# Two moves inside the pair body of a cross-attention kernel: the scaling of the previous pair's output on POOL, and the adding of the output halves on DVE

### What does this kernel compute?

```python
a = _layer_norm(audio_kv, ln_gamma, ln_beta)
Q = (hidden_states @ Wq.T).reshape(B, Tt, HEADS, HEAD_DIM).transpose(0, 2, 1, 3)
K = (a @ Wk.T).reshape(B, Ta, HEADS, HEAD_DIM).transpose(0, 2, 1, 3)
V = (a @ Wv.T).reshape(B, Ta, HEADS, HEAD_DIM).transpose(0, 2, 1, 3)
scores = jnp.einsum('bhtd,bhsd->bhts', Q, K) * scale
...
attn = jax.nn.softmax(scores, axis=-1)
out = jnp.einsum('bhts,bhsd->bhtd', attn, V)
out = out.transpose(0, 2, 1, 3).reshape(B, Tt, D)
out = out @ Wo.T
return hidden_states + jnp.tanh(gate) * out
```

### What was edited?

In DVE's body, `o_add(k, 0)` moves from ahead of the accumulations of the second half to behind them and behind the two `k_low`. In POOL's body, `o_scale(k - 1)` moves from behind the two `p_low` of the second half to ahead of them. No instruction is added or removed, and every wait keeps its value.

```diff
@@ DVE body
                 subtract(k, 1, 1)
                 if begun:
                     inverse_sums(k - 1)
-                o_add(k, 0)
                 accumulate_both(k, b, j, 1, kind)
                 if not last:
                     k_low(k, 0)
                     k_low(k, 1)
+                o_add(k, 0)
                 column_sums(k, 0)
@@ POOL body
                 if kind == "prepare":
                     for i in range(KT // 2):
                         x_low(b, i, (b + 1) % 2)
+                if begun:
+                    o_scale(k - 1)
                 p_low(k, 1, 0)
                 p_low(k, 1, 1)
-                if begun:
-                    o_scale(k - 1)
```

### What did one profiled run look like?

The page is one execution under the profiler, slowest core; times in us unless marked ns, Lnnn a source line. Parts: engine busy times, 40 slices in busy tenths (PEclk is TensorE's granted clock), DMA queues, the critical chain, the costliest instruction groups (busy, mean ns, idle before and its releaser), DMA issues.

```text
span 2694.2 us, 29043 instructions
## 1 busy us (share of the span) xinstructions
PE 2187.1 (81%) x8960; PEld 1695.7 (63%) x8960; DVE 1712.4 (64%) x2257; ACT 1129.9 (42%) x1578; POOL 1476.4 (55%) x809
## 2 busy tenths in 40 slices
PE   6877778778788787787877878878878778787786
PEld 5666566666666566666666666666656666566664
DVE  7666666666556666666665665656766557666665
ACT  5544534335343354433533435334353334443341
POOL 6877844447444464545645456445564455644444
PEclk9988889889898898988988989889888889898897
DMA  6545344332343323523224333244332442333321
GB/s 231 189 160 191 120 150 146 125 139 80 112 159 116 133 82 110 181 100 128 99 95 179 114 115 119 88 165 138 107 110 96 150 157 88 110 111 126 110 84 59
DMA packets 137175, 341.59 MB, mean 127 GB/s; under 512 B 56576, under 2 KB 57600, under 8 KB 136192
## 3 DMA queue, kind: packets, MB, share of 16 engines
q1 hardware_dynamic: 137088, 340.33, 36.1%
HBM read 288.89 MB, written 51.38 MB: 126 GB/s over the span
## 4 chain that ended last, share of the span: by engine, by line
issue 40%; POOL 38%; PE 13%; DVE 6%; ACT 2%; DMA 1%; POOLq 1%; SPq 0%; ACTq 0%; DVEq 0%
POOL p_lo L925 19%; POOL prob L929 8%; POOL r_b L936 3%; POOL prob L931 3%; DVE xy L764 2%; POOL o_lo L940 2%; PE pj L438 2%; PE pj L442 2%; PE pj L440 2%; PE sc L357 1%; POOL a_lo L959 1%; PE sc L358 1%; DVE prob L719 1%; PE sc L390 1%; PE sc L394 1%
## 5 line engine op out<-in xcount | busy, mean ns | idle before, releaser
L925 POOL TENSOR_TENSOR p_lo<-prob,p_hi 128x1024 fp32r<-128x1024 f32 x256 | 614.1, 2410 | 1050.3 <-ACT p_hi L552 1050.3
L357 PE MATMUL sc<-qt,kt 128*128 128x512 f32 x512 | 260.5, 509 | 378.4 <-issue 284.7
L571 ACT COPY o_tmp<-pv 64x512 f32<-64x512 f32 x128 | 74.4, 581 | 932.6 <-PE pv L383 932.5
L694 DVE TRANSPOSE_TENSOR_REDUCE mq<-sc 128x32 f32<-128x1024 f32 x256 | 310.5, 1237 | 194.1 <-PE sc L358 191.8
L442 PE MATMUL pj<-a_hi,w_lo 128*128 128x512 f32 x1024 | 407.5, 398 | 0.0
L440 PE MATMUL pj<-a_lo,w_hi 128*128 128x512 f32 x1024 | 405.5, 396 | 0.0
L438 PE MATMUL pj<-a_hi,w_hi 128*128 128x512 f32 x1024 | 401.2, 392 | 4.6 <-issue 1.7
L759 DVE TENSOR_TENSOR o<-pv,o_tmp 64x512 f32<-64x512 f32 x128 | 88.2, 689 | 497.8 <-POOL r_b L936 495.8
L357 PEld LDWEIGHTS sc<-qt,kt 128*128 128x128 f32 x512 | 125.1, 244 | 431.9 <-issue 397.6
L764 DVE SCALAR_TENSOR_TENSOR xy<-sc,tg_b,xy 128x1024 f32 (+1 forms) x256 | 317.5, 1275 | 47.5 <-PE sc L394 45.3
L719 DVE TENSOR_TENSOR prob<-sc,m_b 128x1024 f32<-128x1024 f32 x256 | 301.5, 1219 | 4.4
(11 more groups left out here) (88 smaller groups left out, 3892.2 us busy)
## 6 DMA issues: line engine op xcount, KB each, us to landing
w_hi<-kept_hi SPq DMA_DIRECT2D x225, 512.0 KB, 3.6
w_lo<-kept_lo SPq DMA_DIRECT2D x225, 512.0 KB, 4.5
cx<-in_ctx SPq DMA_DIRECT2D x32, 512.0 KB, 5.9
xy<-in_xT SPq DMA_DIRECT2D x32, 512.0 KB, 6.8
kept_hi<-w_hi SPq DMA_DIRECT2D x32, 512.0 KB, 5.1
kept_lo<-w_lo SPq DMA_DIRECT2D x32, 512.0 KB, 5.9
out_y<-xy SPq DMA_DIRECT2D x7, 2048.0 KB, 7.3
w_raw<-in_wq SPq DMA_DIRECT2D x8, 512.0 KB, 4.2
```

The source lines that it names most:

```text
L357: pe.matmul(sc[:, s], kt[:, h, 0, cols], qt[:, h, 0], start=True, stop=False)
L694: dve.tensor_reduce(out=mq[:, 2 * i:2 * i + 2], in_=sc[:, 2 * i:2 * i + 2].rearrange("p s (b j) -> p s b j", j=32), op=ALU.max, axis=mybir ...
L925: pool.tensor_tensor(p_lo[:, 2 * i:2 * i + 2], prob[:, h, 2 * i:2 * i + 2], f32(p_hi[:, 2 * i:2 * i + 2]), ALU.subtract).then_inc(pl_done, 1)
```

### How fast was the old version?

| what | value |
|---|---|
| median of the timed executions | 2690.53 us |
| the profiled execution, its own time | 2696.05 us |
| its span in the trace | 2694.2 us |
| PE busy | 2187.1 us (81%) |
| DVE busy | 1712.4 us (64%) |
| POOL busy | 1476.4 us (55%) |
| ACT busy | 1129.9 us (42%) |
| mean granted clock of PE | 0.891 |
| DVE idle ahead of `o_add` (L759) | 497.8 us, most of it ended by POOL's `r_b` (L936) |
| PE idle ahead of the first product of scores (L357) | 378.4 us |
| POOL idle ahead of `p_low` (L925) | 1050.3 us, ended by ACT's `p_hi` |

### What was predicted before the run?

The prediction took a loop across DVE, POOL and PE to bound plain pairs; savings of 374, 70 and 30 us, less 2 us a batch, sum to 460 us, so 2230 us, with 8 chances in 10 between 2160 and 2330.

### Faster or slower?

The edit saved 19.2% of the run time.

The kernel after takes 2172.45 us (median of four executions, 2169.93 to 2175.74) where the kernel before took 2690.36 us beside it: a ratio of 0.8076 with a 95% interval of 0.8062 to 0.8091, 518 us less. The span of the traced execution fell from 2694.2 to 2172.2 us.

A forecast was written before the change was run, and what follows sets the result against it.

The forecast's parts named there:

- The loop from POOL over DVE to PE: In a plain pair, DVE and PE wait on POOL's late scaling; PE's 6.76 us wait before the scores should vanish.
- The price on POOL: On POOL, scaling ahead of p_low makes p_low slip by 0.4 us, within slack before the value products.
- The clock: Behind PE's wait, half a plain pair runs at granted clock 0.85; full clock saves another 2.0 to 2.4 us.
- A plain pair: A plain pair falls from 40.9 us to about 32, with PE then nearly full.
- The sum over the pairs: Plain pairs 374 us, prepare and switch pairs 70, first batch 30, less 2 a batch for row statistics: 460 us saved.
- The batch ends: Prepare and switch pairs of seven later batches, also waiting on transposes and row preparation: 5 us saved each, 70 us.
- The feared case: Late inverse sums make o_scale hold value products and PE, some 0.5 us net per pair: 2725 us; slower given 0.02.

### Why was the prediction right, and where it was off?

**Main cause.** In a plain pair PE stood idle for 6.8 us because its next scores needed work of DVE (accumulations and the remainders of K) that stood behind `o_add`, the adding of the output halves. `o_add` waited 7.72 us for the scaling of the pair before, which POOL had behind two remainders of 2.4 us each. The change takes that wait away: PE's idle time fell by 383.6 us (507.1 to 123.5), and its products took 138.4 us less, as the granted clock rose from 0.891 to 0.985. Together that is the 522 us of the traced span. With POOL's move alone the kernel took 2238.8 us, with DVE's alone 2349.6 us: the two moves cut one and the same loop, so their gains of 453.5 and 342.8 us don't add, and the second is worth 66 us on top of the first (2238.8 to 2172.5).

**The loop from POOL over DVE to PE: right.** The prediction said that PE's wait ahead of the scores would vanish. It did in the plain pairs: 6.76 us became 0, and the remainders of K were done 1.5 us before PE needed them. The page "PSUM — Partial Sum Buffer" of the Trainium skill, section "Engine vs sequencer instructions", states that the queues of ScalarE, VectorE and GpSimdE are strict FIFO. The traces agree: in the kernel before, accumulations whose products PE had ended by 1426.7 started only at 1433.80, behind `o_add`, and POOL's scaling, whose inverse sums were there at 1425.5, stood behind both remainders of the probabilities until 1431.8.

**The price on POOL: right.** The first remainder of the probabilities was said to slip by 0.4 us within slack. It started 1.43 us behind the end of r_b (1236.96 against 1235.53), and before 0.89 us (1426.36 against 1425.47): a slip of 0.5 us. It ended at 1239.38, and the value products that read it started at 1244.03, 2.9 us behind the scores, where some 3 us had been forecast. So there were 4.6 us to spare.

**The clock: right.** Its cost was put at 2.0 to 2.4 us a pair, from a half of a pair at a granted 0.85 beside one at 1.00. With the old order kept and PE's gap filled by products that nobody reads, the kernel took 2613.8 us instead of 2692.3; the plain pairs without row statistics lost 2.3 us on average, and one of 40.9 us lost 2.7. Products of 512 columns started 0.427 us apart behind the wait and 0.227 us apart at full clock, the two levels of 1.2 and 2.4 GHz. The page "TensorE: Matmul & The Clock Gate" of the Trainium skill, section "HAM oscillation — how this bites in real kernels", describes this pattern, a wait in each turn of a loop that starts the next turn cold; the trace agrees.

**A plain pair: near.** One of 40.9 us was to fall to about 32; it fell to 31.1, PE being busy 30.89 us of it.

**The sum over the pairs: 58 us too small, half in the plain pairs and half at the batch ends.** The lengths of the pairs follow from the starts of the spread of the first head's maxima (L713) in the two traces. For the plain pairs of the later batches the prediction counted 360 us: 42 pairs of 8.9 us, less 14 us for row statistics. They lost 391.2 us. There are 43 of them, since the last batch prepares no other and so has seven, and with row statistics they went from 40.5 to 31.4 us on average, 9.1 us each. Two misses partly cancel here: the pair it was worked out from, of 40.9 us, is longer than the average, and it fell further than forecast. The sixth pair of a batch, given 2 us for row statistics, takes 33.1 to 34.0 us now instead of 31.1. The first batch was given 30 us and lost 28.9 up to the start of the second (366.4 to 337.5 us).

**The batch ends: mis-sized, and for a reason.** The pairs that prepare a batch and switch to it were given 5 us each, for 14 pairs 70 us. There are twelve of them in the later batches, and they lost 101.1 us: 10.1 us each prepare pair and 6.7 us each switch pair. In the fifth batch the prepare pair went from 47.4 to 37.6 us and the switch pair from 41.3 to 34.2 us. The prediction took part of their long time for transposes and row preparation. In fact the same wait had a second victim there. In the prepare pair both output pairs of a half use the same half of `sc`, so PE's second one waits for the first accumulation, which stood behind `o_add`. PE's waits over the whole kernel before (total us, times, longest):

```profile
PE sc L357 <- issue: 284.7, 42, 6.9
PE sc L357 <- DVE kt L752: 89.7, 14, 7.5
PE sc L390 <- DVE xy L764: 71.9, 14, 11.5
```

The first two are the waits ahead of the scores; the third is that of the prepare pairs, and it fell to 1.3 us in the kernel after. PE's waits in one prepare pair, before:

```profile
PE sc L390 <- DVE xy L764: 9.7, 2, 9.4
```

and in the stretch around the prepare pair, after:

```profile
PE pv L364 <- DVE m_cols L700: 2.1, 2, 2.0
PE sc L455 <- ACT cx L598: 0.8, 1, 0.8
PE sc L390 <- DVE xy L764: 0.5, 1, 0.5
```

The wait of 9.4 us was in the trace before, under another line than that of the scores.

**The feared case didn't come.** The prediction named one way to a slower kernel: inverse sums that come later than the probabilities and hold the value products through POOL's new order. The scaling does wait for them now, 344.5 us in all on POOL, but in a plain pair the high parts of the probabilities are ready only 0.7 us before the scaling ends, and PE has no wait for them there. Over the whole kernel PE waits 1.8 us for such remainders, and waited 1.1 us before.

### What carries over to other kernels?

When an engine's list has an instruction that waits for a slow neighbour, look at what stands behind it in the list and needs nothing of it: that work is what the wait really costs. Look for every place where the delayed result is used, also in the rare stages of the loop, as the wait shows there under other lines. And count a long gap on PE twice, once for its length and once for the products behind it that run at half the clock: here 6.8 us and 2.3 us a pair. Two moves that open the same loop must not be counted twice.

### What did the runs show of the hardware that was not expected?

A wait of PE of about 2.1 us can bring the lower clock or not. With DVE's move alone PE waits about that long for DVE's maxima (L700) in nearly every plain pair. One of these waits, of 2.14 us, ended at 1229.33; this is another, in the same trace:

```profile
1295.96 0.32 PE L364 MATMUL pv<-ident,m_cols 128*128 128x128 f32 x1 [2.16 <-DVE m_cols L700]
```

Behind the first PE stayed at full clock for the whole pair; behind the second part of the next 8 us ran at the lower level. Windows behind the two waits (start:end, us, busy us of PE, PEld, DVE, ACT, POOL, granted clock, DMA share, GB/s):

```profile
1230.90:1264.90 34.00, 31.67 (x141) 24.84 (x140) 25.35 (x33) 15.30 (x21) 19.33 (x10) 1.00 0.53 194
```

```profile
1296.00:1304.00 8.00, 8.00 (x32) 6.45 (x32) 5.55 (x8) 3.35 (x5) 1.00 (x2) 0.79 0.03 9
```

The first five plain pairs of a batch range from 33.3 to 35.4 us in this kernel: one of 33.3 us has a mean granted clock of 1.00, one of 35.3 us has 0.94. In the kernel before with PE's gap filled by extra products, such pairs all take 37.9 to 38.2 us. What decides between the two was not tried.

With PE's work drawn together, DVE and POOL come to work at the same time more often at the batch ends. The two remainders of x on DVE (L776) took 1.25 us in one prepare pair before, with POOL idle beside them, and 3.02 us in one after, while POOL made its own remainders of x. Over the 18 such instructions on DVE the median went from 0.68 to 1.41 us; the longest took 2.89 us in both kernels.

```profile
1646.88 1.25 DVE L776 TENSOR_TENSOR x_lo<-xy,x_hi 128x512 fp32r<-128x512 f32 x2
```

```profile
1341.82 3.02 DVE L776 TENSOR_TENSOR x_lo<-xy,x_hi 128x512 fp32r<-128x512 f32 x2
```

```profile
1342.56 3.44 POOL L954 TENSOR_TENSOR x_lo<-xy,x_hi 128x512 fp32r<-128x512 f32 x2
```

The two on POOL took 2.49 us before and 3.44 us now. The page "SBUF — State Buffer" of the Trainium skill, section "Summary: rules for kernel authors", states that when a DVE instruction has two SBUF inputs and the GpSimd instruction reads SBUF, the one that issues second waits until the first is finished. These rows agree: the four instructions took 4.18 us side by side, where two on each engine took 1.25 and 2.49 us before, 3.74 us in sum. But no run took one of the two away, so the cause of the 1.8 us on DVE is argued and not shown.
